# One-hots of the last scatter chunks moved to GpSimd and ScalarE, with bank and order changes in four later places

### What does this kernel compute?

```python
edge_index = jnp.stack([src, dst])
# L0: dense attention, 8 heads, with an edge-weight bias
bias = full((n, n), -1e9); bias[diag, diag] = 0
bias = bias.at[dst, src].set(edge_weight)            # the last edge of a pair counts
attn = softmax(q @ k.T / sqrt(64) + bias); h = layer_norm(x + (attn @ v) @ Wo.T + bo)
x = norm(x + layer_norm(h + h @ W1.T + b1))
# L1: alpha + mean over out-edges of beta
x = norm(x + x @ wc + segment_sum((x @ wn)[dst], src) / counts + bias)
# L2: attention over edges, softmax over the heads' axis, then a feed-forward block
x = norm(x + L2(x, edge_index, ...))
# L3: linear layer on [x, mean over in-edges of x]
x = norm(x + concatenate([x, neighbor_mean], -1) @ W.T + b)
```

### What does the change do?

The source one-hots of chunks 12 to 15 are made like those of 2 to 11, in the space of the query weights (`WA[:, 0]`), which are dead once the last query product is done. GpSimd subtracts before the scatter; ScalarE squares and rectifies chunk 12 before the scatter and chunks 13 to 15 inside it, one operation behind each of the passes 3 to 8. VectorE's `src_hots` leave the scatter. The transposition of `A_SD`'s last block comes after BETA's first product. The ring's count of banks starts anew at the first X2 transposition, so that this one takes the last bank. Of the two late output evictions the first comes before the second standard deviation. The last block of Z2 is computed in two halves of 256 columns in two banks, each taken by itself, with statistics of each half. The diff:

```diff
@@ -28,7 +28,9 @@
 ROWS = CODE + 3
 BIT = 16.0
 PAIRS = NG // 2
-EARLY = 3 * NI // 4
+EARLY = NI
+BEFORE = 3 * NI // 4 + 1
+RECTIFIED_AT = {c: (BEFORE + (c - 3) // 2, (c - 3) % 2) for c in range(3, 9)}
 AT_QUERIES = 7
 AHEAD = 3
 NEG = -1000000000.0
@@ -91,10 +93,12 @@
     for b in range(NB + 1):
         if b:
             add("BETA", (b - 1,), "A")
+        if b == 1:
+            add("AD", (NB - 1,), "A")
         if b < NB:
             add("X1T", (b,), "A")
-        for m in range(NB // 2, NB if b == 0 else NB // 2):
-            add("AD", (m,), "A")
+        if b == 0:
+            add("AD", (NB // 2,), "A")
         if b:
             add("ALPHA", (b - 1,), "D")
     for b in range(NB):
@@ -124,7 +128,7 @@
             add("Z1", (b - 1,), "D")
     for b in range(NB):
         add("NST", (b,), "A")
-    for b in range(NB):
+    for b in range(NB + 1):
         add("Z2", (b,), "D")
     return order
 
@@ -135,6 +139,14 @@
 for _k, (_name, _engine) in enumerate(ORDER):
     EMPTIED[_name] = (_engine, 1 + sum(e == _engine for _, e in ORDER[:_k]))
 
+
+
+def first_of_part(name):
+    if POS[name] >= POS[("ST", 0, 0)]:
+        return POS[("ST", 0, 0)]
+    if POS[name] >= POS[("X2T", 0)]:
+        return POS[("X2T", 0)] - R + 1
+    return 0
 
 
 def ring_banks():
@@ -147,7 +159,7 @@
         if name[0] == "S":
             turn += turn % R == held
         elif name[0] != "V":
-            turn = POS[name] - (POS[("ST", 0, 0)] if POS[name] >= POS[("ST", 0, 0)] else 0)
+            turn = POS[name] - first_of_part(name)
         bank_at[name] = turn % R
         held = turn % R if name[0] == "V" else held if name[0] == "S" else None
         before[name] = last_in.get(turn % R)
@@ -210,6 +222,7 @@
         eps = sb("eps", [P, 1])
         st = sb("st", [P, STAT_SLOTS, 8])
         mv = sb("mv", [P, STAT_SLOTS, 2])
+        last_st = sb("last_st", [P, 2, 6])
         sd = sb("sd", [P, STAT_SLOTS, 1])
         rstd = sb("rstd", [P, STAT_SLOTS, 1])
         nmax = sb("nmax", [P, H * NB])
@@ -266,8 +279,10 @@
         dst_hot = slots(xf[:, 1024:2048].bitcast(BF16))
         weight_hot = slots(RB[:, :, :].rearrange("p b n -> p (b n)"))
         def src_hot_of(c):
-            return early_hot[c // 8][:, c % 8, :, :, :] if c < EARLY else src_hot[:, c % 2, :, :, :]
-
+            return early_hot[c // 8][:, c % 8, :, :, :] if c < 12 else last_hot[:, c - 12, :, :, :]
+
+        last_hot = WA[:, 0, :, :].rearrange("p k n -> p (k n)").bitcast(BF16).rearrange(
+            "p (c q n j) -> p c q n j", q=GI, n=P, j=2)
         src_wide = slots(WB[:, :, :].rearrange("p b n -> p (b n)"))
 
         cnt_g = hf[:, 256:768].rearrange("p (q b n) -> p q b n", q=GI, b=NB)
@@ -485,6 +500,8 @@
 
             pool.wait_ge(dst_hot_ready, 2 * GI)
             for c in range(2, EARLY):
+                if c == 12:
+                    wait_full(pool, ("QT", NB - 1))
                 pool.tensor_tensor(src_hot_of(c),
                                    iota_2[:, :, :].rearrange("p (q n) j -> p q n j", q=1).broadcast_to([P, GI, P, 2]),
                                    lo_key[:, c * CH:(c + 1) * CH].rearrange("p (q n j) -> p q n j", n=1, j=2).broadcast_to(
@@ -631,19 +648,23 @@
                 act.activation(rows_l[:, r * 1024:(r + 1) * 1024], turned_codes[0], ACT.Copy).then_inc(rows_l_ready, 1)
                 act.wait_ge(codes_turned, 2 * r + 2)
                 act.activation(rows_r[:, r * 1024:(r + 1) * 1024], turned_codes[1], ACT.Copy).then_inc(rows_r_ready, 1)
-            def early_hots(c):
-
-                act.wait_ge(key_distance, c - 1)
-                act.activation(src_hot_of(c), src_hot_of(c), ACT.Square).then_inc(distance_squared, 1)
-                act.wait_ge(distance_squared, c - 1)
-                act.activation(src_hot_of(c), src_hot_of(c), ACT.Relu, bias=1.0, scale=-1.0).then_inc(early_ready, 1)
-
-            for c in range(2, EARLY):
-                early_hots(c)
+            def early_part(c, part):
+
+                if part == 0:
+                    act.wait_ge(key_distance, c - 1)
+                    act.activation(src_hot_of(c), src_hot_of(c), ACT.Square).then_inc(distance_squared, 1)
+                else:
+                    act.wait_ge(distance_squared, c - 1)
+                    act.activation(src_hot_of(c), src_hot_of(c), ACT.Relu, bias=1.0,
+                                   scale=-1.0).then_inc(early_ready, 1)
+
+            for c in range(2, BEFORE):
+                for part in range(2):
+                    early_part(c, part)
                 if c == 3:
                     for b in range(NB):
                         evac(("QT", b), QB[:, b, :], bias=q0s[:, 0, b:b + 1], scale=SCALE)
-                if c % 3 == 1:
+                if c % 3 == 1 and c < 11:
                     evac(("KT", c // 3 - 1), KB[:, c // 3 - 1, :], bias=col[:, 1, c // 3 - 1:c // 3])
             evac(("KT", NB - 1), KB[:, NB - 1, :], bias=col[:, 1, NB - 1:NB])
 
@@ -684,6 +705,8 @@
                         if 1 <= q <= 2 and c + AHEAD < NI:
                             take_beside(beside_scatter()[c + AHEAD][q - 1])
                     take_value(c)
+                    if c in RECTIFIED_AT:
+                        early_part(*RECTIFIED_AT[c])
             with act.Else():
                 for c in range(-AHEAD, NI):
                     for name in beside_scatter()[c + AHEAD] if c + AHEAD < NI else ():
@@ -726,10 +749,11 @@
             turned(("X1T", 0), XT, 0)
             std()
             std()
-            for m in range(NB // 2, NB):
-                evac(("AD", m), A_DS[:, m, :])
+            evac(("AD", NB // 2), A_DS[:, NB // 2, :])
             for b in range(1, NB + 1):
                 evac(("BETA", b - 1), KB[:, b - 1, :])
+                if b == 1:
+                    evac(("AD", NB - 1), A_DS[:, NB - 1, :])
                 if b < NB:
                     turned(("X1T", b), XT, b)
                 if b == 1:
@@ -780,9 +804,9 @@
                 act.activation(sum_tree[:, u % 2, 3, :], sum_tree[:, u % 2, 3, :], ACT.Exp,
                                scale=-1.0).then_inc(inverse_ready, 1)
 
-            def take_out(half):
+            def take_out(half, parts=(0, 1)):
                 n = slice(half * UN, (half + 1) * UN)
-                for i in range(2):
+                for i in parts:
                     act.wait_ge(out_full, NB + 2 * half + i + 1)
                     act.activation(XT[:, 2 * i:2 * i + 2, n], bank[2 * half + i].rearrange("p (j n) -> p j n", n=UN),
                                    ACT.Copy).then_inc(out_taken, 1)
@@ -805,9 +829,9 @@
                     take_inside(name)
             invert(NU - 1)
             act.preload_act_table_set("sqrt_and_others")
-            for _ in range(NB // 2):
+            for i in range(2):
                 std()
-            take_out(1)
+                take_out(1, (i,))
             for b in range(NB // 2):
                 act.wait_ge(side_full, 2 + b + 1)
                 act.activation(XT[:, :, b * P:(b + 1) * P], bank[b].rearrange("p (k n) -> p k n", k=NB),
@@ -1003,12 +1027,11 @@
                             base = window_start(word, (q + 1) % GI)
                         if more:
                             dst_part(c + 2, q)
-                        if more and q == GI - 1 and c + 2 >= EARLY:
-                            src_hots(c % 2, chunk(lo_key, c + 2))
                         fold(g + q, q, win)
                         if more:
                             weight_part(c + 2, q)
             with dve.Else():
+                dve.wait_ge(early_ready, BEFORE)
                 dve.tensor_copy(dst_rel, dstT).then_inc(rebuild_step, 1)
                 with dve.Fori(0, NWIN) as w:
                     dve.wait_ge(rebuild_step, w * 6 + 1)
@@ -1202,10 +1225,34 @@
                         dve.wait_ge(dve_step, s)
                         outer[b - 1] = moments(spread_of(X[:, b - 1, :]))
 
-            def plain_norms(name, scales, dst, done):
+            def halved_norm(name, scales, dst, done, before):
+
+                b, k = NB - 1, n_stats[0] % STAT_SLOTS
+                n_stats[0] += 1
+                for half in range(2):
+                    n = slice(half * UN, (half + 1) * UN)
+                    wait_full(dve, (name, b + half))
+                    dve.scalar_tensor_tensor(out=HH[:, b, n], in0=bank_of((name, b + half))[:, 0:UN],
+                                             scalar=scales[:, b:b + 1], in1=RB[:, b, n], op0=ALU.mult,
+                                             op1=ALU.add).then_inc(dve_emptied, 1)
+                    if half == 0:
+                        r = inverse_std(before)
+                    wait_emptied(dve, (name, b + half))
+                    spread = step(dve.bn_stats(last_st[:, half, :], HH[:, b, n]))
+                    if half == 0:
+                        normed(dst[:, b - 1, :], HH[:, b - 1, :], r).then_inc(done, 1)
+                dve.wait_ge(dve_step, spread)
```

(23 more changed lines are left out.)

### Where does the old version spend its time?

The page is one execution under the profiler, slowest core; times in us unless marked ns, Lnnn a source line. Parts: engine busy times, 40 slices in busy tenths (PEclk is TensorE's granted clock), DMA queues, the critical chain, the costliest instruction groups (busy, mean ns, idle before and its releaser), DMA issues.

```text
span 475.8 us, 7062 instructions
## 1 busy us (share of the span) xinstructions
PE 452.6 (95%) x2281; PEld 283.4 (60%) x2281; DVE 300.6 (63%) x641; ACT 194.5 (41%) x386; POOL 141.0 (30%) x155
## 2 busy tenths in 40 slices
PE   6999999998688999999999999999999999999995
PEld 2533366665657999444444788665755886444442
DVE  6779999989869774569404635858896400664015
ACT  5779766665349772122110344424331331011110
POOL 4298044443461017000001626545510450000000
PEclk9999999999889999999999999999999999999999
DMA  7800000000035006074400000001003100000002
GB/s 259 312 0 1 1 3 0 2 3 0 2 137 220 1 2 232 34 277 164 128 27 0 1 0 1 1 0 64 26 1 137 40 1 0 1 0 0 0 1 88
DMA packets 13602, 25.82 MB, mean 54 GB/s; under 512 B 896, under 2 KB 1280, under 8 KB 13568
## 3 DMA queue, kind: packets, MB, share of 16 engines
q1 hardware_dynamic: 13568, 25.38, 15.0%
HBM read 24.33 MB, written 1.05 MB: 53 GB/s over the span
## 4 chain that ended last, share of the span: by engine, by line
PE 75%; DVE 16%; issue 3%; ACT 2%; DVEq 2%; DMA 0%; POOL 0%; POOLq 0%; SPq 0%; ACTq 0%
PE ring L1297 25%; PE banks L1498 6%; PE ring L1303 4%; PE ring L1336 4%; PE ring L1621 3%; PE banks L1559 3%; PE banks L1637 3%; PE ring L1637 3%; PE ring L1720 3%; PE banks L1438 2%; PE banks L1547 2%; DVE HH L895 2%; PE ring L1407 2%; DVE W_SD L978 2%; DVE X L940 2%
## 5 line engine op out<-in xcount | busy, mean ns | idle before, releaser
L1297 PE MATMUL ring<-G,WA 128*128 128x512 f32 x160 | 70.2, 593 | 1.2 <-DVE HH L1124 0.9
L1297 PEld LDWEIGHTS ring<-G,WA 128*128 128x128 f32 x160 | 29.8, 190 | 36.1 <-issue 35.6
L484 POOL TENSOR_TENSOR A_SD<-A_SD,HH 128x128 f32 x64 | 33.4, 522 | 56.4 <-ACT HH L670 46.2
L1438 PE MATMUL banks<-RB,WB 128*128 128x128 f32 x256 | 45.6, 306 | 0.0
L621 ACT ACTIVATE sd<-mv,eps 128x1 f32<-128x1 f32 x32 | 9.4, 294 | 84.6 <-DVE mv L1098 84.6
L520 POOL TENSOR_TENSOR RB<-X,vec 128x512 f32<-128x512 f32 x8 | 10.0, 1274 | 99.9 <-DVE X L1120 73.0
L1438 PEld LDWEIGHTS banks<-RB,WB 128*128 128x128 f32 x256 | 37.5, 208 | 0.0
L1124 DVE TENSOR_TENSOR HH<-ring,RB 128x512 f32<-128x512 f32 x10 | 6.9, 692 | 48.0 <-PE ring L1297 42.9
L607 ACT ACTIVATE WA<-ring 128x512 f32<-128x512 f32 x42 | 24.2, 591 | 30.8 <-PE ring L1303 30.8
L1242 DVE TENSOR_REDUCE G<-ring 128x256 f32<-128x2048 f32 x8 | 18.3, 2291 | 24.1 <-PE ring L1621 24.1
L895 DVE TENSOR_REDUCE HH<-banks 128x6 f32<-128x768 f32 x32 | 29.2, 953 | 5.0 <-PE banks L1362 4.9
(11 more groups left out here) (210 smaller groups left out, 941.3 us busy)
## 6 DMA issues: line engine op xcount, KB each, us to landing
WA<-in_wqkv SPq DMA_DIRECT2D x2, 1024.0 KB, 8.0
WB<-in_wo SPq DMA_DIRECT2D x2, 1024.0 KB, 8.1
WC<-in_w SPq DMA_DIRECT2D x2, 1024.0 KB, 7.6
G<-in_w SPq DMA_DIRECT2D x1, 2048.0 KB, 12.9
G<-in_w SPq DMA_DIRECT2D x2, 1024.0 KB, 6.7
WA<-in_xT SPq DMA_DIRECT2D x4, 256.0 KB, 4.4
WA<-in_wqkv SPq DMA_DIRECT2D x4, 256.0 KB, 4.6
vec<-in_g SPq DMA_DIRECT2D x4, 256.0 KB, 7.5
```

What stands on the lines that cost most here:

```text
L484: pool.tensor_tensor(win, win, cnt_g[:, q, :, :], ALU.add).then_inc(group_added, 1)
L1297: last = nc.tensor.matmul(t[:, :], lhs(k), rhs_(k), start=(k == 0), stop=(k == n_k - 1))
L1438: last = nc.tensor.matmul(weights, src_wide[:, slot_, q, :, j], weight_hot[:, slot_, q, :, j], start=False, stop=(j == 1), skip_group_chec ...
```

### How fast was the old version?

| | |
|---|---|
| median of three runs | 478.35 us |
| profiled execution | 477.59 us, span 475.8 us |
| TensorE busy | 452.6 us (95%) |
| VectorE busy | 300.6 us (63%) |
| ScalarE busy | 194.5 us (41%) |
| GpSimd busy | 141.0 us (30%) |
| the chain that ended last | TensorE 75%, VectorE 16%, issue 3% |

### Did it help?

Run time went down by 0.52%.

With the change the kernel takes 475.62 us (median of five runs, 474.54 to 476.33) against 478.27 us before, a ratio of 0.9948 (95% interval 0.9936 to 0.9961): faster by 2.65 us. The forecast was 473.0 us, a gain of 5.35 us on 478.35 us, with a range from 471.2 to 475.4. The profiled execution took 475.59 us, its span is 473.6 us.

A forecast was written before the change was run, and what follows sets the result against it. The scatter runs with VectorE and TensorE at nearly the same pace, its tail bound by VectorE; 478.35 - 3.4 (scatter) - 0.7 (BETA) - 0.4 (output eviction) - 0.9 (last block) = about 473.0 us, range 471.2 to 475.4.

The forecast's parts named there:

- the scatter: In the scatter: taking four source one-hots off VectorE gains 3.4 us of the last chunks' 5.3 us excess.
- ScalarE's six operations mostly fit its gaps: In the scatter: six added ScalarE operations of about 1.05 us each run mostly in ScalarE's gaps.
- two of them, behind a value eviction, hold up a count: In the scatter: two of ScalarE's additions follow a value eviction and hold up a count; one reason for 3.4 of 5.3 us.
- The excess of the last chunks: Scatter, 104.93 to 128.56 us: four chunks take 23.63 us, 5.3 us over four of 4.59 us; 3.4 us taken as gain.
- The later places: Behind the scatter: three smaller terms on TensorE's path (0.7 us, net nothing, 0.44 us) and the halved last Z2 block (0.9 us).
- BETA's first product on a bank freed earlier: At BETA's first product: most of its 0.94 us wait goes, a gain of 0.7 us.
- The X2 transpositions' new wait against the score products' lost one: Score products lose a 0.77 us wait, first X2 transposes gain one of about 0.75 us: net nothing.
- The late eviction: Output eviction placed ahead of the second norm: removes 0.44 us.
- The last block in halves: At the end, last Z2 block halved: the 0.75 us take and part of the statistics leave the chain, 0.9 us.
- The strongest way to a slower time: In the scatter: six ScalarE operations each delay counts by 1.05 us, 6.3 us lost against 5.3 gained; about 480 us.

### Why was the prediction wrong?

The direction was right; the gain was forecast as 5.35 us and measured as 2.65 us. Most of the difference lies in one term of the sum, the scatter. Four source one-hots were taken off VectorE and made by GpSimd and ScalarE, and the forecast gave that 3.4 us. The two traces show 1.13 us in the scatter (83.08 us before, 81.95 us with the change, first widening to last weight operation), of which 0.53 us are lost again before the first attention product.

The 2.27 us missing in the scatter have two parts. With the change but without ScalarE's six operations inside the scatter, it took 80.80 us: the four one-hots gave 2.28 us, 1.12 us less than forecast. ScalarE's six operations, as the change places them, took the other 1.15 us back.

**Where the scatter's gain went, the main cause.** GpSimd's count adds run beside VectorE's one-hot and weight operations and stretch them: a one-hot from 0.28 to 0.57 us, a weight operation from 0.42 to 0.60 us. VectorE can't make that good, as it waits for no other engine from 63 to 127 us, before and after, so each hit lengthens the scatter. Before the change, from 80 to 103 us no such operation was stretched. With it, eight were in that stretch, and a chunk took about 4.94 us from 86.67 us on instead of 4.59 us. The stretching itself is not new: before the change nine operations were hit from 57 to 80 us. ScalarE's widening of the source one-hots, by which the forecast took the pace, kept 4.59 us there, and VectorE fell behind it, from 3.99 us to 5.09 us at 91.67 us. With the new hits VectorE was 5.85 us behind at 92.52 us and then stayed 5.7 to 6.2 us behind: from there the widening goes at VectorE's pace. With GpSimd's adds cut to one column and everything else as in the change, no operation was stretched, the chunk stayed at 4.59 us and the kernel took 0.9876 of the time before instead of 0.9948; the scatter took 78.13 us instead of 81.95 us. So up to 3.8 us of the scatter's time with the change belong to this contention. That is more than the 2.27 us missing, as part of it was there before the change too.

- The Trainium skill states, in "SBUF — State Buffer", section "Who interferes with whom", that a VectorE instruction with two SBUF inputs contends with a GpSimd instruction that reads SBUF, and that the order of issue decides who blocks. The trace agrees: with the change the one-hots (two SBUF inputs) that start while an add runs take 0.43 us in the mean (22 of them), the others 0.28 us (34), while the masking operation on the weight window, with one SBUF and one PSUM input, takes 0.29 us either way. The other way round, the adds that start while a one-hot or weight operation runs take 0.53 us in the mean (35), the others 0.46 us (29).

**What set it off.** The forecast said that ScalarE's six operations mostly fit its gaps, and that two of them, behind a value eviction, hold up a count; it took this, with what else of the last chunks' excess was not the one-hots', as 1.9 us. The hold is there: behind pass 3 the count evictions of the next pass start at 77.48 us instead of 76.59 us. As a delay it costs nothing: the widening was back in step one chunk later, with the change (82.09 us) as with the one-column adds. Its cost is that GpSimd's adds come at other moments and fall on VectorE's operations, which then set the pace. With the six operations behind passes 4, 5, 6, 8, 9 and 10 the pace stayed at 4.59 us up to 90.83 us, the scatter took 80.95 us and the kernel 0.9919 of the time before; with the six left out altogether 80.80 us and 0.9918. So ScalarE's 6.3 us of work cost 0.15 us, and their place 1.0 us.

**The excess of the last chunks was credited to the wrong cause.** The forecast saw that the last four chunks took 23.63 us, 5.3 us more than four of 4.59 us, and took 3.4 us of that as the source one-hots' and the wait for them. But the wait was ScalarE's; VectorE, which waits for no other engine there, was relieved of four operations of 0.68 us, 2.7 us at most. With none of ScalarE's operations in the scatter the last chunks still took 4.93 us and more, as GpSimd's adds fell on VectorE's operations there too. Only with the one-column adds did they keep 4.59 us, up to 113.56 us. The sign of it stood in the trace before, weight operations of 0.59 us among ones of 0.41 us in the last chunks, and was not read as contention.

**A term that wasn't in the sum.** Behind the scatter the first row minimum took 1.78 us instead of 0.69 us, beside GpSimd's value adds. With those cut to one column it took 0.69 us and the stage was 1.09 us shorter. Before the change the adds hit the second minimum, for 0.34 us (1.03 instead of 0.69 us). By the traces the stage between the scatter and the first attention product lost 0.53 us.

**The later places were right, but for one.** BETA's first product on a bank freed earlier: 0.7 forecast, 0.66 by the traces. The X2 transpositions' new wait against the score products' lost one: forecast as nothing, a loss of 0.28 us (+1.12 and -0.84 us), since the transpositions now start 0.90 us behind the start of the take that they wait for (264.30 and 263.40 us), where before they started 0.20 us ahead of it (264.37 and 264.57 us); the forecast had counted the take's 0.75 us alone. This is read from the traces; no run tried it by itself. The late eviction: 0.44 forecast, 0.51 measured. The last block in halves: 0.9 forecast, 0.81 measured. With these alone and the scatter as before, the kernel took 0.9967 of the time before (1.6 us), as the sum of the traces has it (1.7 us).

**The strongest way to a slower time** was that every one of ScalarE's operations delays its chunk in full; that didn't come: behind pass 3 the widening was late by 0.3 us, at 77.80 us, and made it good in the next chunk.

What stays open: why the slower step also sets in without ScalarE's additions (the first late widening is then at 109.45 us) was not tried by itself. In the traces of before, of the other passes and of the six operations left out, a weight operation of 0.72 us at an add stands ahead of it. In every trace, too, one of VectorE's issue gaps between two passes is 0.72 us instead of 0.36 us (before at 106.02 us, with the change at 107.67 us, with the one-column adds at 104.42 us).

### What carries over to other kernels?

Before work is moved between engines in a stage where two of them run at nearly the same pace, look for operations of one line with two durations, and at what runs beside the longer ones: that is the price that a shift in time can raise or remove. Take the pace from the engine that never waits: the widening here kept 4.59 us while VectorE fell behind it by 1.1 us. A change that only moves a third engine's work by a microsecond can bring hits into passes that had none; the place of the added work mattered more here (1.0 us) than its amount (0.15 us for 6.3 us of work). Taking work off such an engine gives at most the time of that work, here 2.7 us, where 3.4 us were forecast. When an excess is credited to an operation, check that the pace without it was set by something that will hold in the last passes too.

### What did the runs show of the hardware that wasn't expected?

- How long a stretched operation lasts follows from when it starts: with the change, each of the fifteen one-hots that began up to 0.27 us behind the start of a GpSimd add ended 0.60 to 0.61 us behind that start, whether it took 0.57 us (begun 0.04 us behind) or 0.33 us (begun 0.27 us behind). A value add stretched a row minimum by 1.09 us.
- The scatter has two steady paces with the same work, 4.59 and about 4.94 us per chunk. In the change a hold of 0.8 us (77.48 against 76.59 us, less the 0.10 us by which the traces are shifted) stands ahead of the step from the first to the second, and with the operations behind other passes the step came later. With the adds cut to one column only the first pace was seen, but for two chunks of 4.88 and 4.89 us, each made good in the next, and the last two, where less work was left.
